# Normalization of the first layer in chunks of its own, and third-layer scores on 64 rows in rounded parts, with position terms that VectorE adds

### What is the reference?

```python
x = x + lambda_layer(_gn(x))       # first layer
x = x + masked_attention(_gn(x))   # second layer, 16 heads of 64
x = x + _L2_conv_ref(_gn(x))       # third layer, below
x = x + tensor_train_conv(_gn(x))  # fourth layer

def _gn(v, G=32, eps=1e-5):
    ...
    return ((g - m) / jnp.sqrt(s + eps)).reshape(v.shape)

# third layer: 16 heads of 64 channels, H = W = 16
attn = jnp.einsum('bqc,bkc->bqk', q * scale, k)
rel_h = jnp.einsum('bhwc,hkc->bhwk', rq, Rh)
rel_w = jnp.einsum('bhwc,wkc->bhwk', rq, Rw)
attn = attn + rel_h[:, :, :, :, None] + rel_w[:, :, :, None, :]
attn = jax.nn.softmax(attn, axis=-1)
out = attn @ v
```

### What does the change do?

In the first layer, batches of chunks become (1, 1, 1, 2, 3). ScalarE writes the high parts straight from the input, half by half, instead of from a finished y; the differences for the low parts are shared by VectorE and GpSimd. GpSimd takes the first power ahead of its first two weight splits. Constants and the position table of the first layer are loaded by SyncE behind the inputs.

In the third layer, scores are twelve products on 64 rows in rounded parts, as in the second. The position products have the queries as their stationary operand: 24 products per item with both tables beside each other. Each query's row of 32 values per table is evacuated by ScalarE, written to DRAM, and read back by eight transfers whose start moves with the query's place, so that each partition gets its own 16 values. VectorE sums the row and column terms to 256 columns per query tile and adds them to the scores in PSUM ahead of the maxima. The buffers `qh` and `ql` are doubled, also in the second layer.

```diff
@@ -270,36 +270,49 @@
                 nc.vector.transpose(coef[:, i, :, :].rearrange("p a k -> p (a k)"),
                                     gn_wide[:, :, :].rearrange("p a k -> p (a k)")).then_inc(self.coef, 1)
 
-            def y(self, eng, c, images, ytmp, done):
-                i = next(i for i, (c0, c1) in enumerate(self.batches) if c0 <= c < c1)
+            def batch(self, c):
+                return next(i for i, (c0, c1) in enumerate(self.batches) if c0 <= c < c1)
+
+            def head(self, c):
+
+                i = self.batch(c)
+                nc.scalar.wait_ge(self.coef, i + 1)
+                for h in range(2):
+                    for b in (2 * h, 2 * h + 1):
+                        k = c * B + b
+                        last = nc.scalar.activation(XB[:, h, 0, c, b % 2 * N:b % 2 * N + N], xT[:, c, b * N:(b + 1) * N],
+                                                    ACT.Identity, bias=coef[:, i, 1, k:k + 1], scale=coef[:, i, 0, k:k + 1])
+                    last.then_inc(self.hi, 1)
+
+            def y(self, eng, c, ytmp):
+
+                i, h = self.batch(c), int(eng is nc.scalar)
                 eng.wait_ge(self.coef, i + 1)
                 if c >= 2:
-                    eng.wait_ge(self.hi, c - 1)
-                    eng.wait_ge(self.lo, c - 1)
-                for b in images:
+                    eng.wait_ge(self.lo[h], c - 1)
+                for b in (2 * h, 2 * h + 1):
                     k = c * B + b
                     dst, src = ytmp[:, c % 2, b * N:(b + 1) * N], xT[:, c, b * N:(b + 1) * N]
                     scale, shift = coef[:, i, 0, k:k + 1], coef[:, i, 1, k:k + 1]
-                    if eng is nc.scalar:
+                    if h:
                         last = nc.scalar.activation(dst, src, ACT.Identity, bias=shift, scale=scale)
                     else:
                         last = nc.vector.tensor_scalar(dst, src, scale, shift, ALU.mult, ALU.add)
-                last.then_inc(done, 1)
-
-            def rest(self, c, ytmp):
-                nc.vector.wait_ge(self.y_dve, c + 1)
-                nc.vector.wait_ge(self.hi, c + 1)
-                y = ytmp[:, c % 2, :].rearrange("p (h n) -> p h n", h=2)
-                nc.vector.tensor_tensor(XB[:, :, 1, c, :], y, XB[:, :, 0, c, :].bitcast(F32), ALU.subtract).then_inc(self.lo, 1)
-
-            def head(self, c, ytmp):
-                nc.scalar.wait_ge(self.y_dve, c + 1)
-                nc.scalar.wait_ge(self.y_act, c + 1)
-                y = ytmp[:, c % 2, :].rearrange("p (h n) -> p h n", h=2)
-                nc.scalar.activation(XB[:, :, 0, c, :], y, ACT.Copy).then_inc(self.hi, 1)
-
-            def ready(self, c, lo):
-                nc.tensor.wait_ge(self.lo if lo else self.hi, c + 1)
+                last.then_inc(self.y_act if h else self.y_dve, 1)
+
+            def rest(self, eng, c, ytmp):
+
+                h = int(eng is nc.gpsimd)
+                eng.wait_ge(self.y_act if h else self.y_dve, c + 1)
+                eng.wait_ge(self.hi, 2 * c + h + 1)
+                y = ytmp[:, c % 2, h * HALF:h * HALF + HALF]
+                eng.tensor_tensor(XB[:, h, 1, c, :], y, XB[:, h, 0, c, :].bitcast(F32), ALU.subtract).then_inc(self.lo[h], 1)
+
+            def ready(self, c, h, lo):
+                if lo:
+                    nc.tensor.wait_ge(self.lo[h], c + 1)
+                else:
+                    nc.tensor.wait_ge(self.hi, 2 * c + h + 1)
 
         def group_moments(step, steps):
 
...
@@ -449,23 +462,46 @@
                     sp.dma_start(xT[:, c, 0:HALF], A["x"][c][:, 0:HALF]).then_inc(x_in[c], 16)
                     if c in (0, 1):
                         w_load(sp, c)
+                sp.dma_start(bn[:, :], A["bn"]).then_inc(consts_in, 16)
+                sp.dma_start(ident[:, :], A["ident"]).then_inc(ident_in, 16)
+                sp.dma_start(maskf[:, :, :], A["mask"].rearrange("a p n -> p a n")).then_inc(consts_in, 16)
+                sp.dma_start(bias[:, :], A["bias"]).then_inc(consts_in, 16)
                 for n in range(2, SLOTS0 + 2):
                     w_load(sp, n)
+                    if n == CK:
+                        sp.dma_start(ET[:, :, :], A["emb"]).then_inc(et_in, 16)
 
             @block.gpsimd
             def _(pool):
                 nc.gpsimd.memset(neghalf[:, :], -0.5).then_inc(memset_done, 1)
                 pool.wait_ge(memset_done, 1)
-                for n in range(2):
-                    w_split(pool, n)
+
+                def rest(c):
+                    norm.rest(nc.gpsimd, c, ytmp)
+
                 norm.power(0)
+                w_split(pool, 0)
+                w_split(pool, 1)
                 norm.power(1)
+                rest(0)
+                norm.power(2)
+                rest(1)
+                w_split(pool, 2)
+                rest(2)
+                norm.power(3)
+                w_split(pool, 3)
+                w_split(pool, 4)
+                rest(3)
+                rest(4)
+                w_split(pool, 5)
+                norm.power(4)
                 pool.wait_ge(bn_step, 1)
                 nc.gpsimd.tensor_tensor(bns[:, 1, :], bns[:, 0, :], neghalf[:, 0:10], ALU.pow).then_inc(bn_pow, 1)
-                for c in range(2, CK):
-                    if c == 3:
-                        norm.power(2)
-                    w_split(pool, c)
+                rest(5)
+                w_split(pool, 6)
+                rest(6)
+                w_split(pool, 7)
+                rest(7)
                 for n in range(CK, SLOTS0):
                     w_split(pool, n)
 
...
                 nc.vector.memset(mv[:, :, :], 0.0)
                 stats(0)
-                norm.aggregate((0,), 1)
-                norm.group_stats(0)
+                groups(0)
                 stats(1)
                 norm.coefficients(0)
                 y(0)
+                rest(0)
+                groups(1)
                 stats(2)
-                stats(3)
-                norm.aggregate(range(1, 4), 4)
-                norm.group_stats(1)
-                rest(0)
                 norm.coefficients(1)
                 y(1)
+                rest(1)
+                groups(2)
+                stats(3)
+                norm.coefficients(2)
+                y(2)
+                stats(4)
+                rest(2)
...
@@ -562,14 +604,9 @@
             def _(act):
                 for c in range(CK):
                     act.dma_start(xT[:, c, HALF:T], A["x"][c][:, HALF:T]).then_inc(x_in[c], 16)
-                act.dma_start(ident[:, :], A["ident"]).then_inc(ident_in, 16)
-                act.dma_start(maskf[:, :, :], A["mask"].rearrange("a p n -> p a n")).then_inc(consts_in, 16)
-                act.dma_start(bn[:, :], A["bn"]).then_inc(consts_in, 16)
-                act.dma_start(bias[:, :], A["bias"]).then_inc(consts_in, 16)
-                act.dma_start(ET[:, :, :], A["emb"]).then_inc(et_in, 16)
                 for c in range(CK):
-                    norm.y(nc.scalar, c, (2, 3), ytmp, norm.y_act)
-                    norm.head(c, ytmp)
+                    norm.head(c)
+                    norm.y(nc.scalar, c, ytmp)
                 act.wait_ge(bn_step, 4)
                 for i, (dst, at) in enumerate(((VT[:, 0, :], 0), (VT[:, 1, :], 2), (KT[:, 0, :], 4), (KT[:, 1, :], 6))):
...
@@ -712,14 +749,18 @@
 
     oh = carve(0, [P, CK, HALF], F32R)
     ol = carve(4096, [P, CK, HALF], F32R)
-    qh, ql, kh, kl = (carve(8192 + HALF * i, [P, HALF], F32R) for i in range(4))
-    qa = carve(10240, [KROWS, 2, HALF])
-    ka = carve(11264, [KROWS, 2, HALF])
-    qp = carve(12288, [P, HALF])
+    kh, kl = (carve(8192 + HALF * i, [P, HALF], F32R) for i in range(2))
+    qh, ql = ([carve(at + HALF * i, [P, HALF], F32R) for at in (9216, 10240)] for i in range(2))
+    kf = carve(11264, [P, HALF])
+    both_rel = carve(11776, [P, 2, 2, SIDE, SIDE])
     v = carve(12800, [P, 4, P])
     vT = carve(13312, [P, HALF])
     prob = carve(13824, [P, 4, 2, N])
     rel = carve(15872, [P, 2, 64])
+    rel_hi, rel_lo = (carve(16000 + P * i, [P, 2, 64], F32R) for i in range(2))
+    all_rel = carve(19456, [P, 4, 2, 2, 32])
+    own_rel = carve(19968, [P, 2, 4, 48])
+    strips = nc.dram_tensor("strips", (2, HALF, P), F32).ap()
     probT = carve(16384, [P, 4, HALF])
     nmax = sb(outer, "nmax", [P, 4, 2])
     psum_ = sb(outer, "psum", [P, 4, 2])
...
                     pe.wait_ge(v_evac, i)
                 if c == 0 and kind == "K":
                     pe.wait_ge(k_hi, i)
-                    pe.wait_ge(k_lo, min(i, LO_KEYS))
+                    pe.wait_ge(k_lo, i)
                 if i and c == 0 and kind == "V":
                     pe.wait_ge(q_hi, i + 1)
                     pe.wait_ge(q_lo, i + 1)
+                    if layer_of(i) == 2:
+                        pe.wait_ge(rel_evac, 2 * (i - LO_KEYS) + 2)
                 if i == c == 0:
                     evacuated(pe, len(groups) - 8 + bank_of(i, kind))
                 if i % PAIRS == 0 and kind == "Q":
```

(266 more changed lines are left out.)

23 lines of the change are left out of this document (2 added, 21 removed).

### What does the profiler show before the change?

The page is one execution under the profiler, slowest core; times in us unless marked ns, Lnnn a source line. Parts: engine busy times, 40 slices in busy tenths (PEclk is TensorE's granted clock), DMA queues, the critical chain, the costliest instruction groups (busy, mean ns, idle before and its releaser), DMA issues.

```text
span 1358.9 us, 20597 instructions
## 1 busy us (share of the span) xinstructions
PE 1314.7 (97%) x7728; PEld 1057.3 (78%) x7728; DVE 673.4 (50%) x1449; ACT 449.7 (33%) x1093; POOL 628.9 (46%) x715
## 2 busy tenths in 40 slices
PE   4899979999999999999999999999999999999998
PEld 3688867478888888888888787787887787778787
DVE  5523443875665425665533455454255564457222
ACT  2230123034453302444321344433024444343222
POOL 3333269345554565555555444434654534365000
PEclk9899979999999999999999999999999999999999
DMA  6111104022222232222222222212322212120011
GB/s 198 39 47 44 35 21 114 24 65 78 73 70 77 71 99 81 71 71 77 72 79 86 63 63 63 61 49 64 94 76 63 63 48 66 60 62 16 1 62 62
DMA packets 57570, 89.23 MB, mean 66 GB/s; under 512 B 7328, under 2 KB 20288, under 8 KB 57472
## 3 DMA queue, kind: packets, MB, share of 16 engines
q1 hardware_dynamic: 55472, 84.60, 21.3%
q10 hardware_dynamic: 2000, 3.32, 0.7%
HBM read 79.50 MB, written 4.19 MB: 62 GB/s over the span
## 4 chain that ended last, share of the span: by engine, by line
PE 83%; issue 1%; DVE 1%; ACT 1%; POOL 0%; ACTq 0%; DVEq 0%; POOLq 0%
PE PS L1055 51%; PE PS L1564 5%; PE PS L1105 5%; PE PS L1125 4%; PE PS L882 3%; PE PS L1141 2%; PE PS L1097 2%; PE PS L889 2%; PE PS L895 2%; PE PS L1151 2%; PE PS L1170 2%; PE PS L1581 2%; PE PS L1116 1%; DVE part L398 1%; PE PS L1169 0%
## 5 line engine op out<-in xcount | busy, mean ns | idle before, releaser
L1055 PE MATMUL PS<-XB,w_hi 128*128 128x512 f32 x1024 | 350.9, 402 | 1.2 <-POOL w_lo L220 1.2
L218 POOL CAST w_hi<-w_raw 128x512 fp32r<-128x512 f32 x195 | 123.3, 632 | 378.5 <-PE PS L1055 269.4
L220 POOL TENSOR_TENSOR w_lo<-w_raw,w_hi 128x512 fp32r<-128x512 f32 x195 | 254.6, 1306 | 15.6
L1055 PEld LDWEIGHTS PS<-XB,w_hi 128*128 128x128 f32 x1024 | 192.5, 188 | 43.1 <-issue 2.2
L1055 PE MATMUL PS<-XB,w_lo 128*128 128x512 f32 x512 | 199.8, 390 | 0.0
L1055 PE MATMUL PS<-XB,part 128*128 128x512 f32 x768 | 196.1, 399 | 0.0
L1268 ACT ACTIVATE part<-PS,nmax 128x256 f32<-128x256 f32 (+1 forms) x256 | 111.6, 444 | 244.3 <-DVE nmax L1372 170.4
L1055 PEld LDWEIGHTS PS<-XB,part 128*128 128x128 f32 x768 | 140.8, 188 | 28.5
L218 POOL CAST part<-part 128x512 fp32r<-128x512 f32 x85 | 54.0, 635 | 146.5 <-PE PS L1055 146.3
L1382 DVE TENSOR_SCALAR part<-part,prec 128x256 f32<-128x256 f32 (+1 forms) x256 | 119.1, 507 | 4.5
L1372 DVE TENSOR_REDUCE nmax<-PS 128x2 f32<-128x512 f32 x64 | 43.8, 690 | 152.8 <-PE PS L1105 152.8
(11 more groups left out here) (139 smaller groups left out, 2034.0 us busy)
## 6 DMA issues: line engine op xcount, KB each, us to landing
w_raw<-in_w SPq DMA_DIRECT2D x187, 256.0 KB, 2.6
part<-in_w SPq DMA_DIRECT2D x85, 256.0 KB, 2.6
out_x<-xT SPq DMA_DIRECT2D x16, 256.0 KB, 2.1
xT<-in_x ACTq DMA_DIRECT2D x8, 256.0 KB, 9.0
xT<-in_x SPq DMA_DIRECT2D x8, 256.0 KB, 11.3
w_raw<-in_w SPq DMA_DIRECT2D x16, 128.0 KB, 3.7
part<-in_emb ACTq DMA_DIRECT2D x1, 961.0 KB, 12.9
part<-part SPq DMA_DIRECT2D x8, 112.0 KB, 2.2
```

The source lines that it names most:

```text
L218: pool.tensor_copy(hi, raw).then_inc(w_hi_done, 1)
L220: pool.tensor_tensor(lo, raw, hi.bitcast(F32), ALU.subtract).then_inc(w_ready, 1)
L1055: m = nc.tensor.matmul(PS[:, bank, :], wt[:, (c % 4) * P:(c % 4) * P + P], rhs(hl, c), start=c == k == 0, stop=c == CK - 1 and k == 2)
```

### How long did it take before?

| | |
|---|---|
| time, median of 3 | 1360.88 us |
| the profiled execution's own time | 1360.71 us |
| its span | 1358.9 us |
| TensorE (PE) busy | 1314.7 us, 97% |
| VectorE (DVE) busy | 673.4 us, 50% |
| GpSimd (POOL) busy | 628.9 us, 46% |
| ScalarE (ACT) busy | 449.7 us, 33% |

### What was expected?

The prediction took TensorE to bound the third layer: 1361 us, less 35 on scores and position products, plus 6 of waits, less 6 at the start, gives 1326 us, range 1306 to 1344.

### Did it help?

New time over old: 0.9654, so faster.

The changed kernel takes 1311.83 us (median of 4 runs; 1311.57 to 1312.8), the kernel before 1358.99 us beside it: ratio 0.9654, 95% interval 0.9632 to 0.9675, so 47 us faster by that ratio. One of the four runs of the kernel before took 2200.6 us, which lifts that median; the other three took 1356.9 to 1360.9, and later medians of the same kernel are 1357.4 and 1358.2 us. The forecast was 1326 us in a range of 1306 to 1344.

The account below looks back on a forecast made before the run.

Parts of the forecast that it names:

- The bound: Third layer: TensorE limits, busy 100.0 of 100 us from 750 to 850; VectorE comes to some 19 of 24.5 us an item.
- Scores and position products: Third layer, TensorE: 1.7 us saved on scores and 0.5 on position products an item, together 35 us in 16 items.
- New waits: Third layer: scores to probabilities grows about 1.8 us into 6 us of cover; 0.4 us of wait an item, 6 us.
- The adds: Third layer, VectorE: four adds and four sums of 512 columns added per item, near 0.69 us each.
- The trip through DRAM: Third layer's position sums: some 9 us available before they are wanted, trip estimated at 8 with two landings and nine issues.
- The start: First layer: power ahead of weight splits lets TensorE begin near 12, not 19.68; later arrivals give part back, 6 us gained.

### Why the time came out as it did, and where the forecast was off

**The main cause.** The kernel went from 1359 to 1312 us mainly because TensorE spends 2.44 us less in each of the third layer's 16 items on scores and position products. A head's scores now use 64 rows, and the two heads of a pair alternate on the upper and lower half of TensorE's rows, where products of both halves run side by side. The third layer's part alone gave 1323.8 us against 1357.4. Plain f32 scores and position products on 64 rows, with no rounded parts, gave 1310.5 us, ratio 0.965, the same as the full change, so with the heads alternating the rounding adds nothing to the whole. With the rounded products but the scores of one head after the other it was 1322.7 us, ratio 0.974: about 11 us hang on that order, which shows the overlap. They are not the whole gain: twelve rounded products in sequence take 1.25 us, less than the 1.64 or 1.92 of the old group of four plain products of 112 rows. So the new products are cheaper than the old ones even in sequence; how much of that is the rounding and how much the 64 rows, no run separates. The old form, 112 rows with position terms inside, reached over both halves, so two heads could not stand side by side; that this is why it cost more is argued from its layout. The second part of the gain is the first layer's start: alone 1346.3 us, ratio 0.992.

The Trainium skill, "TensorE: Matmul & The Clock Gate", section "Part 3: Packing small matmuls — row/col tiling", says that small products in different row groups of the array run concurrently. This case agrees, for two halves of 64 rows: twelve products take 0.82 to 0.91 us when they alternate and 1.25 in sequence, so less than twice as fast.

**The bound.** The forecast had TensorE as the limit of the third layer, with the other engines under it. Right: after the change TensorE is still busy 100.0 of 100 us from 750 to 850, with VectorE at 84.3 where it was 56.7 (the forecast had it at 19 of 24.5 us an item, 78%). Over the whole third layer after (667.8 to 1191.3 us) TensorE is busy 518.3 of 523.5 us and VectorE 361.8.

**Scores and position products.** The forecast took 1.7 us off an item's two score groups and 0.5 off its position products, 35 us in 16 items. The traces show 1.83 and 0.61, so 2.44 x 16 = 39 us. The mechanism was right and the two sizes were low together by 4 us. An item's two old groups took 1.64 and 1.92 us, and only the first was read; its two new ones take 0.91 and 0.82 where 0.8 was put for each; the new position products take 1.35 where 1.4 was estimated, the old ones 1.96 as read. That the heads' alternation is what makes a group so short the forecast did not say; it took the time from the second layer's group, which alternates too.

**New waits.** The forecast allowed 6 us for the longer way from scores to probabilities. The trace has 3.4 us in five waits of at most 0.9. The adds cost 0.69 us as forecast; the sums in SBUF took 0.90 on average over all 64 and not 0.69, but stand ahead of the scores, and no wait of TensorE is put down to them. 39 - 3.4 = 35.6 us agrees with the 35.1 that the third layer got shorter, and with 33.6 in the run that had this part alone.

**The trip through DRAM.** It was forecast to fit. It costs TensorE nothing that the trace shows: ScalarE's evacuation starts at 762.80 in the item shown, the write is issued at 763.48, the eight reads from 765.78 to 770.70, and VectorE sums at 773.11 with no wait of its own, 1.4 us before the scores are done at 774.49. The margin is thin: in six other places VectorE did wait for the strips, 7.9 us in all and at most 2.2, and none of TensorE's five waits for probabilities follows one of them within 10 us.

**The start.** This step failed in size: 6 us were forecast, 11.1 measured. The forecast gave TensorE's start near 12 us (it is 12.61, from 19.68) and supposed that part of these 7 us would be lost again in later arrivals. Instead more was gained on the way: the products of the 8 chunks, up to the first layer's queries, took 54.2 us from their start before (19.68 to 73.85) and 47.6 after (12.61 to 60.18), 6.6 less. The profile before had shown the reason, a wait of 5.2 us for GpSimd's weight split in the middle of that stretch, and the forecast did not price it. Behind that wait TensorE lost 2.5 us more at a lower clock (the rows are in the last section), and after the change neither is there; some small gaps, 1 us together, are new. GpSimd works its queue in order, and there the power of the last batch of four chunks, which waits for the statistics of the last input chunk, stood ahead of the split of chunk 3's weights. GpSimd's timeline before:

```profile
41.62 0.55 POOL L265 TENSOR_TENSOR gn<-gn,neghalf 128x1 f32<-128x1 f32 x1 [11.17 <-DVE gn L316]
42.12 0.61 POOL L218 CAST w_hi<-w_raw 128x512 fp32r<-128x512 f32 x1
```

It idled 11.2 us on the power with splits queued behind. Moving the first power ahead of the first splits, which is all that the forecast credited, gave 3.2 us (ratio 0.998) and left this wait at 5.5. With the old batches of chunks and the rest of the first layer's part, so with that split ahead of the power, the wait was gone, one of 2.2 us stood a chunk later, and the kernel kept about 8 of the 11 us. So the small batches account for about 3, which is not clear of noise (the interval of that run allows none to 6), and removing the GpSimd block is a part of the rest; what direct high parts and the shared low parts each give stays open.

With the two parts as measured alone, 1357.4 - 33.6 - 11.1 = 1312.7 us, against 1311.8 measured. The 14 us between forecast and result all lie on one side: the forecast counted from 1361 where the medians are 1357 to 1359, took 35 us off the products for 39, allowed 6 us of waits for 3.4, and gave the start 6 for 11.1.

### What carries over to other kernels?

Before a product is widened in rows to save instructions, ask whether two narrow ones on different row halves could run side by side; then put them next to each other in the queue, as the gain depends on the order. Terms folded into a product's spare rows may not be free: here they took it to 112 rows, past half, and adding them on VectorE, which had idle time, was cheaper. In the start of a kernel, look for in-order queues in which an operation that waits for late data stands ahead of one that another engine needs now: here the wait in the middle, with the slow stretch behind it, was worth about as much as the earlier start (7.7 and 7.1 us).

### What did the runs show of the hardware that was not expected?

Three rounded products and one plain f32 product over the same 64 rows and 256 columns cost nearly the same: a group of twelve rounded takes 0.82 to 0.91 us, of four plain 0.97 to 1.07. That is with the two row halves alternating; in sequence the twelve rounded ones take 1.25.

The pause of TensorE in the first layer of the kernel before cost more than itself. There, from 44 us on, after the wait of 5.2 us, the mean granted clock was 0.56 of full speed, between its levels of 1.2 and 2.4 GHz:

```profile
44.00:50.00 6.00, 5.88 (x15) 4.67 (x16) 3.62 (x7) 4.29 (x7) 1.96 (x3) 0.56 0.30 90
```

A chunk is 24 products. Its timeline shows 16 of them from 44.12 to 50.28, 6.16 us, and the next 16 from 50.28 to 53.91, 3.63 us:

```profile
44.12 3.78 PE L624 MATMUL PS<-XB,w_hi 128*128 128x512 f32 x8 [5.18 <-POOL w_lo L220]
47.70 2.74 PE L624 MATMUL PS<-XB,w_lo 128*128 128x512 f32 x8
50.28 3.79 PE L624 MATMUL PS<-XB,w_hi 128*128 128x512 f32 x16
53.91 1.98 PE L624 MATMUL PS<-XB,w_lo 128*128 128x512 f32 x8
```

So 2.5 us more were lost behind the pause of 5.2, half as much again. The loss varies: with the third layer changed and the first as before, 16 products behind a wait of 5.6 us took 5.20 us at a mean clock of 0.70. That is part of why the start differs between runs of the same code.

SyncE needs 4.92 us to issue the eight small reads, 0.6 us each, in the timeline of DMA issues after; a weight load follows right behind them. GpSimd waits 1.5 us for a later one at 773.54, but TensorE has no wait for weights in the third layer:

```profile
763.48 0.38 SPq L1533 DMA_DIRECT2D strips<-part  x1
765.78 4.92 SPq L1541 DMA_DIRECT2D part<-strips  x8
770.75 0.46 SPq L204 DMA_DIRECT2D w_raw<-in_w  x1
```
